# A three-stage transformer kernel: new instruction orders in the paired feed-forward stage, and b_out added by VectorE at the attention eviction

## What was changed

ScalarE no longer evicts the attention output; VectorE does, adding `b_out` in the same instruction (`attn_out`), and GpSimd's separate addition of `b_out` (`add_bo`) is gone. The staging buffers `ao` of the attention output go from three to two. The rounded W1 input `q16` gets two buffers in place of one, so that a rounding waits for the transpose of two tiles before and not for the one just before it. In the loops over the pairs, the order of the calls is new on VectorE, ScalarE, GpSimd and the DMA queue of SyncE; what each call computes is as before. The loops of before stand in the listing above, so of the two large loops only the new lines are shown; `...` marks the lines left out.

```diff
@@ -147,7 +147,8 @@
             yT = sb("yT", [128, DT * TA], F32R, pa)
             woutT = sb("woutTr", [128, DT * D], F32R, pa)
             gu = [sb(f"gu{i}", [128, TA], F32, pa) for i in range(2)]
-            ao = [sb(f"ao{i}", [128, D], F32, pa) for i in range(3)]
+            ao = [sb(f"ao{i}", [128, D], F32, pa) for i in range(2)]
+            bo = sb("bo", [128, D], F32, pa)
             pst = [ps(f"pst{i}", [128, 512], pa) for i in range(2)]
             psu = [ps(f"psu{i}", [128, TA], pa) for i in range(2)]
             psa = [ps(f"psa{i}", [128, D], pa) for i in range(2)]
@@ -156,10 +157,10 @@
         R[0] = sb("R0", [128, D], F32)
         R[1] = sb("R1", [128, D], F32)
         ab = [sb(f"ab{i}", [128, D], F32) for i in range(2)]
-        bo = sb("bo", [128, D], F32)
-        q16 = sb("q16", [128, D], F16)
+        q16 = [sb(f"q16_{i}", [128, D], F16) for i in range(2)]
         qdT = [sb(f"qdT{i}", [128, D], F16) for i in range(2)]
         s5 = sb("s5", [128, 512], F32)
+        spare = sb("spare", [128, 512], F32)
         for i in range(2, 6):
             R[i] = sb(f"R{i}", [128, D], F32)
         tw1 = sb("tw1", [128, 8192], FP8)
@@ -422,15 +422,8 @@
                     g.wait_ge(s_r2, t - 1)
                 else:
                     g.wait_ge(s_tp, 2 * NT)
-                g.wait_ge(ao_st[t % 3], 16 * (t // 3 + 1))
+                g.wait_ge(ao_st[t % 2], 16 * (t // 2 + 1))
                 g.dma_start(ab[t % 2][:], ao_d[rows(t), :]).then_inc(ab_ld[t % 2], 16)
-
-            def add_bo(t):
-                i = t % 2
-                if t == 0:
-                    g.wait_ge(bo_ld, 16)
-                g.wait_ge(ab_ld[i], 16 * (t // 2 + 1))
-                g.tensor_tensor(ab[i][:], ab[i][:], bo[:], op=ALU.add).then_inc(s_ab)
             def store_y(t):
                 g.wait_ge(s_out, t + 1)
@@ -555,16 +539,20 @@
             transpose_q3(0)
             transpose_q3(1)
-            s.wait_ge(ao_st[0], 16 * ((NT + 2) // 3))
-            s.wait_ge(ao_st[1], 16 * ((NT + 1) // 3))
+            s.wait_ge(ao_st[0], 16 * (NT // 2))
+            s.wait_ge(ao_st[1], 16 * (NT // 2))
             for p in range(NP):
-                transpose_a11(p)
-                if p + 1 < NP:
-                    transpose_q3(2 * p + 2)
-                    transpose_q3(2 * p + 3)
-                transpose_a21(p)
-                transpose_a12(p)
-                transpose_a22(p)
+                nxt = 2 * p + 2
+                if p + 1 < NP:
+                    transpose_q3(nxt)
+                if p < NP:
+                    transpose_a11(p)
+                    transpose_a12(p)
+                if p + 1 < NP:
+                    transpose_q3(nxt + 1)
+                if p < NP:
+                    transpose_a22(p)
+                    transpose_a21(p)
         @blk.tensor
@@ -737,6 +725,14 @@
             def w_out_copy(k):
                 v.wait_ge(wo_ld[k], 16)
                 v.tensor_copy(woutT[:, 1024 * k:1024 * (k + 1)], stg[k][:]).then_inc(s_wod)
+
+            def attn_out(t):
+                v.wait_ge(s_a, t + 1)
+                if t == 0:
+                    v.wait_ge(bo_ld, 16)
+                if t >= 2:
+                    v.wait_ge(ao_st[t % 2], 16 * (t // 2))
+                v.tensor_tensor(ao[t % 2][:], psa[t % 2][:], bo[:], op=ALU.add).then_inc(s_ao)
             def ternary(q):
                 v.wait_ge(s_thr, q // NCH + 1)
@@ -800,6 +796,7 @@
                     v.tensor_scalar(nthr[:, i:i + 1], sw[:, i:i + 1], -0.5, None,
                                     op0=ALU.mult).then_inc(s_thr)
                 for tt in range(TPB):
+                    attn_out(TPB * b + tt)
                     for q in tern_chunks(TPB * b + tt):
                         if q == 0:
                             v.wait_ge(s_wic, DT)
@@ -864,7 +861,7 @@
             def quant3(t):
                 v.wait_ge(s_q16, t + 1)
-                v.tensor_scalar(q16[:], q16[:], -MAGIC, None, op0=ALU.add).then_inc(s_qd)
+                v.tensor_scalar(q16[t % 2][:], q16[t % 2][:], -MAGIC, None, op0=ALU.add).then_inc(s_qd)
             def max_h(t, c):
                 m = 5 * (t % 2)
@@ -994,79 +991,81 @@
             scan(NBLK - 1, 6)
             scan(NBLK - 1, 7)
             r2_of(1)
+            attn_out(NT - 4)
             max3(0)
             max3(1)
             scale3(0)
+            attn_out(NT - 3)
             quant3(0)
+            attn_out(NT - 2)
             quant3(1)
...
+            attn_out(NT - 1)
+            for p in range(NP + 2):
+                cur, nxt, old = 2 * p, 2 * p + 2, 2 * p - 4
+                if p >= 2:
+                    stats_f(old + 1)
+                if p + 1 < NP:
+                    resid(nxt)
+                if p < NP:
+                    max_h(cur, 0)
+                if p + 1 < NP:
+                    resid(nxt + 1)
+                if p == 2:
+                    build_t3()
+                if p >= 2:
+                    out(old)
+                if p + 1 < NP:
+                    r2_of(nxt)
+                if p < NP:
+                    max_h(cur, 1)
+                    max_h(cur, 2)
+                    max_h(cur, 3)
+                if 2 <= p <= NP:
+                    sum_s3(p - 1)
+                    sum_s1(p - 1)
+                if p + 1 < NP:
+                    max3(nxt)
+                if 2 <= p <= NP:
+                    sum_s2(p - 1)
+                if p + 1 < NP:
+                    r2_of(nxt + 1)
+                if p < NP:
+                    max_h(cur + 1, 0)
+                if p >= 2:
+                    out(old + 1)
+                if p < NP:
+                    max_h(cur + 1, 1)
+                    scale4(cur)
+                if p + 1 < NP:
+                    max3(nxt + 1)
+                    scale3(p + 1)
+                if 2 <= p <= NP:
+                    p3_add(p - 1)
+                if p < NP:
+                    max_h(cur + 1, 2)
+                if 2 <= p <= NP:
+                    sum_s4(p - 1)
+                if p < NP:
+                    max_h(cur + 1, 3)
+                    quant4(cur, 0)
+                    scale4(cur + 1)
+                if p == 0:
                     build_t1()
...
+                if p == 1:
                     build_t2()
                     build_t4()
...
+                if p + 1 < NP:
+                    quant3(nxt)
+                    quant3(nxt + 1)
+                if 2 <= p <= NP:
+                    c22_add(p - 1)
+                if p < NP:
+                    quant4(cur, 1)
+                if 1 <= p <= NP:
+                    stats_f(2 * p - 2)
+                if p < NP:
+                    quant4(cur + 1, 0)
+                    quant4(cur + 1, 1)
         @blk.scalar
@@ -1111,16 +1110,9 @@
                 a.activation(stg[n % NS1][:], stg[n % NS1][:], AF.Abs, bias=zerov[:],
                              scale=1.0, accum_out=racc[:, c:c + 1]).then_inc(s_abs)
-            def attn_out(t):
-                a.wait_ge(s_a, t + 1)
-                if t >= 3:
-                    a.wait_ge(ao_st[t % 3], 16 * (t // 3))
-                a.activation(ao[t % 3][:], psa[t % 2][:], AF.Identity, bias=zerov[:],
-                             scale=1.0).then_inc(s_ao)
-
             def store_ao(t):
                 a.wait_ge(s_ao, t + 1)
-                a.dma_start(ao_d[rows(t), :], ao[t % 3][:]).then_inc(ao_st[t % 3], 16)
+                a.dma_start(ao_d[rows(t), :], ao[t % 2][:]).then_inc(ao_st[t % 2], 16)
             def w_out_copy(k):
                 a.wait_ge(wo_ld[k], 16)
@@ -1181,9 +1169,9 @@
             def round3(t):
                 a.wait_ge(s_a3, t // 2 + 1)
-                if t >= 1:
-                    a.wait_ge(qdT_ld[(t - 1) % 2], 16 * ((t - 1) // 2 + 1))
-                a.activation(q16[:], R[t % 8][:], AF.Identity, bias=magic[:],
+                if t >= 2:
+                    a.wait_ge(qdT_ld[t % 2], 16 * (t // 2))
+                a.activation(q16[t % 2][:], R[t % 8][:], AF.Identity, bias=magic[:],
                              scale=a3[:, t % 4:t % 4 + 1]).then_inc(s_q16)
             def gelu(t, c):
@@ -1231,57 +1219,51 @@
                 gamma_u(NBLK - 1, k)
             centre(0)
             gamma_u(NBLK - 1, 7)
...
+            centre(1)
+            round3(0)
             store_ao(NT - 4)
...
+            round3(1)
             store_ao(NT - 3)
...
             store_ao(NT - 2)
...
             store_ao(NT - 1)
...
+            for p in range(NP + 2):
+                cur, nxt, old = 2 * p, 2 * p + 2, 2 * p - 4
+                if p < NP:
+                    gelu(cur, 0)
+                    gelu(cur, 1)
+                if p >= 2:
+                    ln4(old)
+                if p < NP:
+                    gelu(cur, 2)
+                if p >= 2:
+                    ln4(old + 1)
+                if p < NP:
+                    gelu(cur, 3)
+                if p + 1 < NP:
+                    centre(nxt)
+                if p < NP:
```

(95 more changed lines are left out.)

## The program it belongs to

```python
# "attention": a linear recurrence over the sequence of 2048 rows
xn = layernorm(x)
u  = xn @ W_in.T + b_in
h_t = lam * h_(t-1) + gamma * u_t          # y = all h_t
a  = y @ W_out.T + b_out + xn
x  = x + layernorm(a)
# feed-forward with quantised products
xq = quant_act(layernorm(x))               # 127 / max|row|, round
h  = gelu(xq @ quant_weight(w1).T)
x  = x + layernorm(quant_act(h) @ quant_weight(w2).T)
```

## Baseline

| | |
|---|---|
| time, median of 3 runs | 2531.46 us (2505.43 to 2535.06) |
| profiled execution | 2505.31 us, span 2503.8 us on the slowest core |
| spans of the 8 cores | 2475.3 to 2503.8 us |
| TensorE matmul busy | 2268.7 us, 91% |
| VectorE busy | 1744.3 us, 70% |
| ScalarE busy | 1207.7 us, 48% |
| GpSimd busy | 793.3 us, 32% |

### Profiler output for the unedited kernel

One profiled execution on the slowest core, in us unless ns is written; L12 is line 12 of the kernel. 1 busy time (PEld: TensorE's weight loads), 2 busy tenths in 40 slices (PEclk: granted clock), 3 DMA queues, 4 the chain that ended last, 5 costly groups with the idle time before them and its releaser, 6 DMA issues.

```text
span 2503.8 us, 33624 instructions; the slowest of 8 cores (2475.3 to 2503.8 us)
## 1 busy us (share of the span) xinstructions
PE 2268.7 (91%) x10260; PEld 1229.0 (49%) x10260; DVE 1744.3 (70%) x2367; ACT 1207.7 (48%) x1157; POOL 793.3 (32%) x1158
## 2 busy tenths in 40 slices
PE   5999999988768899999999999999999999999995
PEld 4787777767423344444444444444444444444442
DVE  4344776677678877777777777777776767777742
ACT  4775776545343444444444444444544444445430
POOL 2222343233322333333333333333333333333201
PEclk9887999989889999999999999999999999999998
DMA  8866778546243344453344444333444444344331
GB/s 259 275 194 209 221 255 272 199 161 242 87 103 66 97 123 103 100 119 93 101 102 126 103 106 111 93 102 101 116 108 101 104 104 100 98 105 111 84 76 43
DMA packets 401250, 329.97 MB, mean 132 GB/s; under 512 B 341424, under 2 KB 341552, under 8 KB 401072
## 3 DMA queue, kind: packets, MB, share of 16 engines
q1 hardware_dynamic: 354416, 158.89, 29.1%
q0 software_dynamic: 36288, 132.14, 14.5%
q10 hardware_dynamic: 10368, 36.78, 3.8%
HBM read 176.76 MB, written 67.11 MB: 97 GB/s over the span
## 4 chain that ended last, share of the span: by engine, by line
PE 59%; DVE 16%; issue 10%; DMA 8%; ACT 4%; POOL 2%; DVEq 1%; ACTq 0%; POOLq 0%; SPq 0%
PE psh L639 20%; PE psB L648 17%; PE psA L648 13%; PE psu L613 6%; DMA xr<-x 3%; PE psa L594 3%; DVE ab L818 3%; DMA wst<-w2T 2%; ACT hb L1196 2%; DVE R L951 2%; DVE bn L821 1%; DVE s L906 1%; DVE bn L822 1%; DMA wi_stg<-winT 1%; DVE tw L954 1%
## 5 line engine op out<-in xcount | busy, mean ns | idle before, releaser
L639 PE MATMUL psh<-w1q,qdT 128*128 128x512 fp8e4 x4096 | 916.2, 385 | 110.1 <-ACT hb L1196 83.7
L639 PEld LDWEIGHTS psh<-w1q,qdT 128*128 128x128 f16 x4096 | 403.7, 99 | 617.8 <-issue 155.7
L1196 ACT ACTIVATE hb<-psh,zerov,g 128x1024 f32<-128x1024 f32 x256 | 304.6, 1203 | 484.6 <-PE psh L639 480.8
L874 DVE TENSOR_REDUCE mxh<-hb 128x1 f32<-128x1024 f32 x256 | 309.5, 1209 | 23.3 <-ACT hb L1196 20.5
L613 PE MATMUL psu<-lnT,winTr 128*128 128x512 f32 x1024 | 260.5, 416 | 38.8 <-ACT gu L1105 34.0
L1203 ACT ACTIVATE hb<-hb,magic,a 128x2048 f16<-128x2048 f32 x128 | 266.6, 2083 | 5.2 <-DVE a L894 4.9
L594 PE MATMUL psa<-woutTr,yT 128*128 128x512 f32 x1024 | 265.1, 414 | 4.0 <-DVE yT L733 4.0
L384 POOL TENSOR_TENSOR gsq<-g 128x2 f32<-128x2 f32 x32 | 34.7, 1086 | 709.7 <-DVE mvf L947 709.7
L613 PEld LDWEIGHTS psu<-lnT,winTr 128*128 128x128 f32 x1024 | 208.0, 205 | 88.5 <-issue 44.2
L648 PE MATMUL psA<-w2q,a 128*128 128x512 fp8e4 x1056 | 240.1, 381 | 8.4 <-ACT t L1223 8.4
L648 PE MATMUL psB<-tw,a 128*128 128x512 fp8e4 x992 | 224.2, 379 | 0.0
(11 more groups left out here) (104 smaller groups left out, 2877.7 us busy)
## 6 DMA issues: line engine op xcount, KB each, us to landing
stg<-w1T SPq DMA_DIRECT2D x64, 512.0 KB, 9.0
aoscr<-ao ACTq DMA_DIRECT2D x64, 512.0 KB, 8.6
ab<-aoscr POOLq DMA_DIRECT2D x64, 512.0 KB, 4.4
R<-x POOLq DMA_DIRECT2D x64, 512.0 KB, 6.7
y<-R POOLq DMA_DIRECT2D x64, 512.0 KB, 3.0
xr<-x POOLq DMA_DIRECT2D x60, 512.0 KB, 11.9
stg<-w2T SPq DMA_DIRECT2D x32, 512.0 KB, 9.3
wst<-w2T SPq DMA_DIRECT2D x32, 512.0 KB, 6.6
```

What stands on the lines that cost most here:

```text
L639: mm = t.matmul(psh[q % 2][:, 512 * hf:512 * (hf + 1)], qdT3[ta % 2][:, j, :], w1q3[:, j, 1024 * c + 512 * hf:1024 * c + 512 * (hf + 1)], ...
L874: v.tensor_reduce(mxh[:, m + c:m + c + 1], hb[t % 2][:, 1024 * c:1024 * (c + 1)], axis=AX.X, op=ALU.max, apply_absolute_value=True).then_i ...
L1196: a.activation(hb[t % 2][:, 1024 * c:1024 * (c + 1)], psh[q % 2][:], AF.Gelu, bias=zerov[:], scale=g3[:, t % 4:t % 4 + 1]).then_inc(s_gel)
```

## Measured

Faster: a run takes 3.1% less time than it did.

| | before | changed |
|---|---|---|
| median | 2518.44 us | 2431.07 us |
| profiled execution, span of the slowest core | 2505.31, 2503.8 us | 2433.79, 2432.2 us |
| TensorE waits for the GELU, slowest core | 83.7 us | 3.6 us |
| TensorE waits for `gu`, slowest core | 34.0 us | 59.2 us |
| first W1 product, median of the 8 cores | 660.5 us | 671.8 us |

The ratio of the changed kernel to the one before is 0.969, with a 95% interval of 0.962 to 0.977. One run of the changed kernel, at 2752.63 us, had a lower granted clock on one die (0.811 to 0.822) and is in the median and not in the ratio. The last two rows split the time in two: the feed-forward stage became 89 us shorter, and the attention stage before it 11 us longer.

What follows compares the result with a forecast made beforehand. TensorE sets the feed-forward pace, waiting only for ScalarE's GELU. 80 us less, 10 and 5 us added: net 65 off the profiled 2505, about 2440; put at 2450 us because measured times run higher, range 2420 to 2500.

Steps and rivals of the forecast that it cites:

- a gain of 80 us in the feed-forward stage: Feed-forward pairs: the new order removes TensorE's wait for ScalarE's GELU, 2.7 us in each of about 30 pairs.
- a cost of 15 us elsewhere: VectorE: 10 us where it takes over evictions while making W2 ternary, and 5 us for the weight sums.
- a term of 10 us: Whole run: likeliest time put at 2450 us, not about 2440, as measured times reach 30 us above the profiled one.
- Taking the bias off GpSimd: GpSimd's addition of the bias: moving it off frees nothing that TensorE waits for.
- 10 us of cost where VectorE makes W2 ternary: VectorE, already late with scans there (TensorE waits 19.6 us), gets 16 evictions in that stretch: 10 us added.
- The way to the other side: VectorE's in-order waits delay scans some 6 us in 16 blocks, pairs' wait moves to W1 input: 2545 us; slower 0.06.
- the pairs' wait: Feed-forward pairs: TensorE's wait for ScalarE's GELU, 2.7 us a pair, expected to go in about 30 pairs.
- The weight sums in the third pair: VectorE, third pair: one of the weight sums now stands ahead of the output addition; 5 us added for the sums.

## Afterwards

### Why the prediction was right

The prediction was 2450 us, from a gain of 80 us in the feed-forward stage and a cost of 15 us elsewhere. The kernel took 2431.07 us, 0.969 of the time before (interval 0.962 to 0.977). Between the profiled executions the net is 71.5 us (2505.31 to 2433.79), where 65 were forecast. The rest of the difference is a term of 10 us that was added because the times before lay up to 30 us above the profiled one; the times of the changed kernel, but for the one at 2752.63 us, lie at 2417.95 to 2433.79 us, none above the profiled one, so that term was not borne out.

**Main cause: one instruction stood in the wrong place.** In each pair ScalarE's second t4 row waited for an addition on VectorE, and the third GELU, which TensorE needed, stood behind it in program order. TensorE lost some 2.7 us a pair, 83.7 us in 31 waits; in the changed kernel it loses 3.6 us. That this wait was the main cost, and the order its cause, was shown by moving one call in the kernel before. With only the third GELU put ahead of the t4 row the wait fell from 83.7 to 2.9 us and TensorE's idle time in the feed-forward stage from 141.5 to 78.5 us (median of the eight cores). With only the addition put earlier they fell to 3.2 and 75.4 us. With the bias moved to VectorE and the old order kept, the wait stayed at 82.5 us.

**The size.** The forecast was 2.7 us in 30 pairs, 80 us; the wait fell by 80.1 us. TensorE's idle time in the feed-forward stage fell by 90 us (141.5 to 51.8), because smaller waits, on which the forecast put nothing, went as well. On the slowest cores TensorE's wait for the transposed W1 input went from 26.4 to 21.9 us, and VectorE's additions on the products (4.6 us before) no longer held it up. In the kernel with only the GELU moved those additions held TensorE up for 21.2 us. The changed order puts them earlier, and VectorE also has less to do without GpSimd's additions beside it; which of the two removes that wait no run separates.

**Luck: the clock cancelled.** The stage became 89 us shorter, about as much as the idle time fell, only because TensorE's busy time in it happened to be equal, 1687.9 and 1689.8 us. The kernel before had a lower clock in mid-stage (0.99 of full between 850 and 2300 us, 1.00 in the changed kernel, slowest cores). The changed kernel had 0.81 on six of its eight cores between 750 and 800 us; on the other two TensorE's busy time was 1670.0 and 1671.0 us. At an equal clock of 0.965 over the whole run, a core took 2475.3 us before and one 2386.9 us after, 88 us less.

**Taking the bias off GpSimd was said to free nothing for TensorE; in the main the runs bear that out.** With that part alone in the kernel before, the wait for the GELU stayed, and at a clock of 0.976 the quickest core took 2459.0 us after 2457.8. Its feed-forward stage was 20 us shorter, 13 us of it by a shorter busy time at a higher clock. The missing additions are not needed for that, since the busy time was as short (1676.0 and 1676.2 us, after 1687.9) in the two kernels with one call moved, which keep them. Why the clock was lower in the kernel before stays open: each kernel's stages are read from one profiled execution. The other 7 us are idle time, mostly waits at the start of the stage; whether the bias or the new places of the first roundings freed them is not shown.

**Attention: the sum held, the step behind it did not.** The forecast put 10 us of cost where VectorE makes W2 ternary, for scans that come late. The wait for late scans grew by more, and elsewhere: TensorE's wait for `gu` went from 34.0 to 59.2 us, between 480 and 640 us only from 19.6 to 22.4 and between 200 and 480 us from 5.9 to 28.4. VectorE, which takes its instructions in order, now waits there for TensorE's attention output and for staging buffers, and the scans behind those waits come late. The forecast left out what paid for most of it. Without the evictions on ScalarE, TensorE's wait of 13.9 us for ScalarE's normalised rows is gone, on all eight cores (0.6 us at most is left). So TensorE's idle time in the attention stage rose only from 87.5 to 94.2 us, and in the two kernels with the attention code unchanged it was 94.7 and 97.8 us. A cost of the forecast's size is neither shown nor ruled out; that the sum came out near is partly luck. With the eviction part alone it can be estimated at some 8 us: 7 us less idle time in the feed-forward stage and 1 us more in the whole, at an equal clock. The first W1 product came 11 us later in the changed kernel, but with the attention code unchanged it began between 634.6 and 696.4 us on the eight cores of one run.

**The way to the other side** was the delay of the scans by some 6 us in each of 16 blocks, 96 us, with the pairs' wait merely moved to the W1 input. Its 2545 us is about 2450 and those 96; the 80 us of the pairs' wait, which would have stayed, were not in it. The delay was real, but on TensorE it came to a quarter of that: its wait for late scans grew by 25 us. It is not mainly the two buffers' doing, since with three of them (and `b_out` left out) it was still 53.6 us. The pairs' wait did not move: TensorE waits for the W1 input twice, 21.9 us in all, both times at the start.

**The weight sums in the third pair** were given 5 us. TensorE waits 3.6 us for the GELU there, once, behind four sums that take VectorE 8.87 us, and that is all that is left of this wait on the slowest core. In the kernel with only the GELU moved, where those sums stand elsewhere, 2.9 us were left, so the cost of the new place is not told apart.

### What to carry to other kernels

When the busiest engine waits a little in every iteration, follow the wait through two engines' program orders before rearranging anything. The releaser's releaser is often one instruction that stands behind an unrelated wait, and moving that one call can bring most of a full reordering (63 to 66 of 90 us of TensorE's idle time here). Move the call that feeds the bottleneck ahead of the one that waits for another engine, and look at the timeline again, since the next limit (0.8 us a pair here) only shows afterwards.

Work moved onto an engine that runs in order brings its waits along: 78.3 us of evictions came with 139.7 us of waiting on VectorE, in place of 73 us of its wait for `gu` (96.3 to 23.6). TensorE's wait for late scans grew by 25 us, but the engine that was relieved gave 14 us back, so add up all of the busiest engine's waits in a stage before putting a price on one. And split a stage's length into the busiest engine's idle and busy time: differences of 12 to 20 us in the feed-forward stage between these kernels were its busy time at another clock, and not waiting.

### What the runs showed of the hardware

Two operations on VectorE took longer while an addition ran on GpSimd. In the kernel before, between 1426 and 1434 us (start, length):

```profile
1427.36 4.66 POOL L433 TENSOR_TENSOR ab<-ab,bo 128x1024 f32<-128x1024 f32 x2 [1.73 <-DMA ab<-aoscr]
1427.45 2.29 DVE L857 TENSOR_SCALAR g<-cl,sw 128x2 f32<-128x2 f32 x1
...
1430.86 1.72 DVE L899 TENSOR_SCALAR hb<-hb 128x2048 f16<-128x2048 f16 x1
```

The operation on two columns took 2.29 us, as long as one GpSimd addition (4.66 us for two), and the f16 one took 1.72 us and ended 0.56 us after the additions; undisturbed it took 0.69 us. With the eviction part alone, and so without the additions, the means between 1000 and 2200 us fell from 1006 to 228 ns and from 856 to 690 ns, and VectorE's busy time between 800 and 2200 us from 1062.65 to 1007.85 us. The Trainium skill, "SBUF — State Buffer", section "Who interferes with whom", says that VectorE and GpSimd share a port pair as an exclusive lock, held for the whole instruction by whoever starts first, and that `tensor_scalar` in its two-port modes needs it. This trace agrees: the operation on two columns began 0.09 us after a GpSimd addition and lasted as long as it. In the order of before, this did not set TensorE's wait for the GELU, which stayed at 82.5 us without the additions.

The granted clock of TensorE differed from core to core within one run while the same code ran. In the kernel with only the GELU moved it was 0.86 to 0.96 of the full 2.4 GHz over the first 630 us, and the feed-forward stage began at 696.4 us on a core at 0.86 and at 634.6 us on one at 0.96. Cores of one die differed as well: 0.96 on cores 0 and 1, 0.87 and 0.86 on cores 2 and 3. In the changed kernel the clock was 0.81 on six cores and 1.00 on cores 0 and 1 between 750 and 800 us; between 1000 and 2300 us it was 1.00 on all eight, with TensorE busy for 1300 of 1300 us.
